# A two-layer kernel with mixture-of-experts: the convolution kernel built inside the routed stage instead of ahead of attention

### What is the reference?

```python
def reference(x, ...):
    xn = _layernorm(x)
    x = x + attention0(xn) + experts0(xn)      # layer 0
    xn = _layernorm(x)
    x = x + long_convolution(xn) + experts1(xn)  # layer 1
    return x

def attention0(xn):        # 16 heads of width 8, q and k normalised, gate from gelu(xn @ Wg1.T)
    ...
def experts0(xn):          # top 2 of 8 experts by softmax of relu(xn @ Wr1) @ Wr2, and a shared expert
    ...
def long_convolution(x):
    A = A_re + 1j * A_im                       # (128, 64)
    dt = jnp.exp(log_dt)
    dtA = A * dt[:, None]
    Ct = (C_re + 1j * C_im) * (jnp.exp(dtA) - 1.0) / A
    P = jnp.exp(dtA[:, :, None] * jnp.arange(L))
    K = 2.0 * jnp.einsum('hn,hnl->hl', Ct, P).real   # the convolution kernel: 128 channels x 256 lags
    y = causal convolution of x with K, per channel
    y = y + x * D
    ...                                        # gelu, projection, gated unit, layer norm
```

### What does the change do?

Where the convolution kernel is made.

The first stage keeps only the start of the powers (the exponentials, sines and cosines, and the inverse of |A|^2), in a new tile `seed`, which lives on. The doublings, the transposes, the products and the store go into `grouped`. There VectorE does one of 18 pieces after its own work in each of the steps 1 to 18; TensorE transposes two tiles in each of the steps 24 to 39 and makes two products in each of the steps 42 to 49, in the unused half of the bank of the step's rows; ScalarE copies the transposes, VectorE the products, and the skip term is now added in that copy. The store is issued on the queue that loads experts and rows, in step 58.

In the first stage the projection of the first batch's q and k now stands behind the transpose of the last router group, the second one behind the last router group, and on VectorE both batches' q and k are taken ahead of the choice of experts. Some tiles have places of their own now (`stackT`, `on`, `onT`, `oT`), others share (`xs` with `blank`, `out_bias`, `out1` and `w_out` with `seed`).

```diff
 # front, VectorE
             coefficients()
             measure(0)
-            begin_powers()
             for g in range(1, GROUPS):
                 measure(g)
                 normalise(g - 1)
             normalise(GROUPS - 1)
-            double(0)
-            double(1)
+            dve.wait_ge(sem["rows_loaded"], 48)
             take_qk(0)
             squares(0)
             seed(0)
-            double(2)
-            choose_first()
             take_qk(1)
             squares(1)
             seed(1)
-            double(3)
-            dve.engine_nop().then_inc(sem["pair"], 1)
+            choose_first()
             choose_two()
             unit(0)
...
 # front, TensorE
                 if g >= 2:
                     make_logits(g - 2)
+                if g == GROUPS - 1:
+                    pe.wait_ge(sem["loaded"], 32)
+                    project_qk(0)
+            project_qk(1)
             pe.wait_ge(sem["rows_loaded"], 48)
             pe.wait_ge(sem["xT_ready"], GROUPS)
             pe.wait_ge(sem["gelu_done"], GROUPS)
-            pe.wait_ge(sem["loaded"], 32)
-            project_qk(0)
             pe.matmul(ps[:, 0, 0:B], wg2[:, :], m["hsum"][:, :], start=True, stop=True).then_inc(sem["gate"], 1)
-            project_qk(1)
             project_qk(2)
-            for q in range(QUADS):
-                turn_pair(q)
             pe.wait_ge(sem["tri"], 1)
-            pe.wait_ge(sem["copied"], QUADS)
             count(pe, m, sem, chosen, ones16, COUNTS)
-            multiply(0)
-            multiply(1)
             turn_q(0)
-            multiply(2)
             turn_k(0)
-            multiply(3)
             project_v(0)
             score(0, 0)
...
             def score(b, p):
                 if p == 0:
                     pe.wait_ge(sem["k_taken"], b + 1)
-                if b == 0 and p == 0:
-                    pe.wait_ge(sem["product_out"], ROUNDS)
...
 # front, the queue of SyncE
-            store_kernel(sp)
-            sp.wait_ge(m["kernel_stored"], 16 * (1 + 8))
+            sp.wait_ge(m["kernel_stored"], 16)
             sp.wait_ge(sem["tabled"], 1)
...
 # grouped
+    FIRST_POWER, FIRST_TURN, FIRST_PRODUCT = 1, 24, 42
+        turned_pairs = lambda t: FIRST_TURN <= t < FIRST_TURN + LOW
+        multiplied = lambda t: FIRST_PRODUCT <= t < FIRST_PRODUCT + LOW // 2
...
 # grouped, SyncE
                 load_own(t)
                 if t + 2 < STEPS:
                     load_rows(t + 2)
+                if t == FIRST_PRODUCT + LOW:
+                    store_kernel()
+            sp.wait_ge(m["kernel_stored"], 16 * (1 + 8))
...
 # grouped, VectorE
+            def square(i):
+                c.did(tt(squares[:, :, :, :], steps[:, i], steps[:, i], ALU.mult))
+                c.link(stt(steps[:, i + 1, :, 1, :], steps[:, i, :, 0, :], 2.0, steps[:, i, :, 1, :], ALU.mult, ALU.mult))
+                c.link(tt(steps[:, i + 1, :, 0, :], squares[:, :, 0, :], squares[:, :, 1, :], ALU.subtract))
+
+            def times(i, part, turn):
+
+                n = 2 ** i
+                factor = steps[:, i, part, turn, :].unsqueeze(1).unsqueeze(1).broadcast_to([P, n, 2, NS])
+                to = cross[:, part, 0:n, :, :] if turn else pair[:, part, new(n), :, :]
+                c.link(tt(to, pair[:, part, known(n), :, :], factor, ALU.mult))
+
+            def joined(i, turn):
+
+                n = 2 ** i
+                to = pair[:, :, new(n), turn, :]
+                c.link(tt(to, to, cross[:, :, 0:n, 1 - turn, :], (ALU.subtract, ALU.add)[turn]))
+
+            def power(t, j):
+
+                k = t - FIRST_POWER
+                if k == 0:
+                    first_steps()
+                elif k == 1:
+                    divided()
+                elif k == 2:
+                    scaled()
+                elif 3 <= k < 12:
+                    i, piece = divmod(k - 3, 3)
+                    if piece == 0:
+                        square(i)
+                    elif piece == 1:
+                        times(i, 0, 0)
+                        times(i, 0, 1)
+                        times(i, 1, 0)
+                        times(i, 1, 1)
+                    else:
+                        joined(i, 0)
+                        joined(i, 1)
+                elif 12 <= k < 16:
+                    times(3, (k - 12) // 2, k % 2)
+                elif k == 16:
+                    joined(3, 0)
+                elif k == 17:
+                    joined(3, 1)
+                    dve.engine_nop().then_inc(sem["pair"], 1)
+
+            def take_product(t, j):
+
+                if multiplied(t):
+                    for k in range(2):
+                        g = 2 * (t - FIRST_PRODUCT) + k
+                        stt(product[:, g, :], ident, seed[:, S_SKIP + g:S_SKIP + g + 1],
+                            ps[:, 4 + j % 2, LOT + P * k:LOT + P * k + P], ALU.mult, ALU.add)\
+                            .then_inc(sem["product_out"], 1)
...
-            staggered([(take_x, 0), (put_y, 2), (weigh, 0)])
+            staggered([(take_x, 0), (take_product, 0), (put_y, 2), (weigh, 0), (power, 0)])
...
 # grouped, TensorE, ahead of the transposes of a step's rows
                 pe.wait_ge(sem["x_ready"], t + 1)
+                if FIRST_TURN + 2 <= t < FIRST_TURN + LOW + 2:
+                    pe.wait_ge(sem["pair_taken"], t - FIRST_TURN - 1)
+                if FIRST_PRODUCT + 2 <= t < FIRST_PRODUCT + LOW // 2 + 2:
+                    pe.wait_ge(sem["product_out"], 2 * (t - FIRST_PRODUCT - 1))
+                if turned_pairs(t):
+                    pe.wait_ge(sem["pair"], 1)
+                    for k in range(2):
+                        n = 2 * (t - FIRST_TURN) + k
+                        pe.transpose(ps[:, 4 + j % 2, LOT + P * k:LOT + P * k + P],
+                                     pair[:, n // LOW, n % LOW, :, :].rearrange("p c n -> p (c n)"), ident)
+                if multiplied(t):
+                    pe.wait_ge(sem["pair_taken"], LOW)
+                    for k in range(2):
+                        g = 2 * (t - FIRST_PRODUCT) + k
+                        lo, hi = (pairT[:, part, 8 * g:8 * g + 8, :].rearrange("p h i -> p (h i)") for part in range(2))
+                        pe.matmul(ps[:, 4 + j % 2, LOT + P * k:LOT + P * k + P], hi, lo, start=True, stop=True)
...
 # grouped, ScalarE
+            def take_pair(t, j):
+
+                if turned_pairs(t):
+                    act.wait_ge(sem["x_ready"], t + 3)
+                    n = 2 * (t - FIRST_TURN)
+                    act.copy(pairT[:, n // LOW, :, n % LOW:n % LOW + 2].rearrange("p h l -> p l h"),
+                             ps[:, 4 + j % 2, LOT:2 * LOT].rearrange("p (l h) -> p l h", l=2))\
+                        .then_inc(sem["pair_taken"], 1)
+
-            staggered([(activate, 0)])
+            staggered([(activate, 1), (take_pair, 0)])
```

More of the change, by code:

```diff
@@ L46 @@
 KPAD = P + T
+S_DT, S_SKIP = 4 * NS, 4 * NS + 1
+S_BASE = S_SKIP + LOW
+S_INV = S_BASE + 3 * 2 * NS
+S_END = S_INV + NS
 WCOLS = E + 2
@@ L181, in build @@
         m["pack0_loaded"] = ctx.enter_context(nc.semaphore("pack0_loaded"))
+        m["seed"] = sb("seed", [P, S_END])
         m["hsum"] = sb("hsum", [HG, B])
@@ L219, in sb @@
             return ctx.enter_context(nc.sbuf_tensor(name, shape, dt))
+        rates = m["seed"]
+        spread = rates[:, S_BASE:S_INV].rearrange("p (i b n) -> p i b n", i=3, b=2)
+        decay, phase, cosine = (spread[:, i, :, :] for i in range(3))
+        turns, scratch = sb("turns", [P, 2, NS]), sb("scratch", [P, 2, NS])
         packs = m["packs"][:, :, :].rearrange("p e n -> p (e n)")
[L222 to L241, removed]
+        n = TILES * E
+        z, below, mask1, mask2 = (packs[:, k * n:(k + 1) * n].rearrange("p (t e) -> p t e", e=E) for k in range(4))
+        hidden = packs[0:HG + R1 + 1, 4 * n:4 * n + 2 * GN].rearrange("p (u n) -> p u n", u=2)
+        junk = packs[0:HG, 4 * n + 2 * GN:4 * n + 2 * GN + 4 * T].rearrange("p (k t) -> p k t", t=T)
+        spare = packs[:, 4 * n + 2 * GN + 4 * T:4 * n + 2 * GN + 4 * T + 2 * n + (STEPS + HALF_LOTS) * E]
         dt1 = sb("dt1", [P, 1])
@@ L270, in front @@
         stack = sb("stack", [P, 2, 2 * H, 4, DK], F16)
-        halves16 = lambda t: t.bitcast(F16).rearrange("p (u g t) -> p u g t", u=2, g=4)
-        stackT = [halves16(begin[:, 0:4 * T]),
-                  halves16(m["blank"][:, :, :].rearrange("p j d -> p (j d)")[:, 0:4 * T])]
+        stackT = [sb("q_stackT", [P, 2, 4, T], F16), sb("k_stackT", [P, 2, 4, T], F16)]
         vext = sb("vext", [P, 2 * VB + VW])
-        oT = share[:, TILES * E:2 * TILES * E].rearrange("p (k t) -> p k t", t=T)
+        probs = sb("probs", [P, 4, 2, 2, T])
+        oT = sb("oT", [P, 2, T])
         rsum = sb("rsum", [P, H, 2])
-        on = begin[:, 4 * T:5 * T].rearrange("p (t d) -> p t d", d=D)
-        onT = begin[:, 5 * T:6 * T]
+        on = sb("on", [P, 2, D])
+        onT = sb("onT", [P, T])
```

(117 more changed lines are left out.)

54 lines of the change are left out of this document (10 added, 44 removed).

### What did one profiled run look like?

The page is one execution under the profiler, slowest core; times in us unless marked ns, Lnnn a source line. Parts: engine busy times, 40 slices in busy tenths (PEclk is TensorE's granted clock), DMA queues, the critical chain, the costliest instruction groups (busy, mean ns, idle before and its releaser), DMA issues. The chain is left out here.

```text
span 1212.2 us, 25575 instructions
## 1 busy us (share of the span) xinstructions
PE 1091.6 (90%) x9245; PEld 789.2 (65%) x9245; DVE 822.6 (68%) x2582; ACT 643.9 (53%) x1069; POOL 720.8 (59%) x902
## 2 busy tenths in 40 slices
PE   3938799999999985999999998999899998899994
PEld 2625355555555544999999995777566676667773
DVE  7987988888888842555445445888775488864442
ACT  3826477777777762444444444565442456543330
POOL 3353587777877862555555552433458477638886
PEclk9959899999999997999999999999999999999998
DMA  9900310000000015777777753212269012265543
GB/s 321 381 1 5 137 63 26 24 29 26 29 29 26 25 40 180 248 253 246 248 247 249 249 175 115 71 53 77 98 197 300 21 57 68 83 226 73 72 54 30
DMA packets 107641, 147.05 MB, mean 121 GB/s; under 512 B 13900, under 2 KB 85772, under 8 KB 107388
## 3 DMA queue, kind: packets, MB, share of 16 engines
q1 hardware_dynamic: 86880, 118.34, 29.2%
q0 software_dynamic: 19680, 26.04, 9.2%
q10 hardware_dynamic: 956, 1.04, 0.3%
HBM read 54.97 MB, written 46.02 MB: 83 GB/s over the span
## 5 line engine op out<-in xcount | busy, mean ns | idle before, releaser
L463 ACT ACTIVATE probs<-ps 128x1024 f32<-128x1024 f32 x256 | 254.5, 1025 | 89.1 <-PE ps L931 86.0
L1095 POOL DMA_INDIRECT slots<-rowbuf,slots x192 | 205.2, 1069 | 59.1 <-issue 36.6
L1224 POOL DMA_INDIRECT y<-slot_y,where x135 | 129.2, 957 | 141.4 <-DVE slot_y L1206 117.5
L1294 ACT ACTIVATE slot_h<-ps,own 128x256 f32<-128x256 f32 x300 | 115.5, 449 | 134.3 <-PE ps L1257 134.3
L950 PE MATMUL ps<-probs,vext 128*32 128x256 f32 x2048 | 137.6, 386 | 0.2 <-issue 0.2
L1257 PE MATMUL ps<-slot_x,own 128*128 128x256 f32 x600 | 131.7, 363 | 3.2 <-issue 3.0
L1269 PEld LDWEIGHTS ps<-own,slot_h 128*128 128x128 f32 x1080 | 131.1, 192 | 3.0
L1269 PE MATMUL ps<-own,slot_h 128*128 128x128 f32 x1080 | 132.5, 275 | 0.0
L1778 ACT ACTIVATE h<-ps,packs 128x512 f32<-128x512 f32 x128 | 85.5, 685 | 88.3 <-PE ps L1606 85.7
L1606 PE MATMUL ps<-xT,packs 128*128 128x512 f32 x256 | 119.7, 605 | 13.2 <-ACT h L1778 13.2
L1556 POOL DMA_INDIRECT out<-xT,where x64 | 99.0, 1547 | 22.6 <-issue 13.4
(11 more groups left out here) (319 smaller groups left out, 2175.5 us busy)
## 6 DMA issues: line engine op xcount, KB each, us to landing
own<-packs SPq DMA_DIRECT2D x75, 578.0 KB, 3.4
toeplitz<-conv_kernel SPq DMA_DIRECT2D x16, 1024.0 KB, 7.7
slots<-blank SPq DMA_DIRECT2D x25, 528.0 KB, 8.0
routed<-y SPq DMA_DIRECT2D x32, 256.0 KB, 3.2
slot_rows<-slots SPq DMA_DIRECT2D x60, 132.0 KB
packs<-in_experts SPq DMA_DIRECT2D x1, 4624.0 KB
packs<-in_experts SPq DMA_DIRECT2D x8, 578.0 KB, 6.3
xT<-slots SPq DMA_DIRECT2D x16, 264.0 KB, 2.8
```

Source lines behind the costliest of these rows:

```text
L463: act.activation(probs[:, p % 4, :, :, :].rearrange("p j k t -> p j (k t)"), ps[:, 2 * (p % 2):2 * (p % 2) + 2, :], ACT.Exp, scale=DK ** - ...
L1095: return pool.indirect_dma_start(m["slot_dram"][layer], bass.IndirectOffsetOnAxis(ap=where, axis=0), m["rowbuf"][:, tile, :], None)
L1224: pool.indirect_dma_start(m["y_dram"][layer], bass.IndirectOffsetOnAxis(ap=where[:, j, h:h + 1], axis=0), y[:, j, h, :], None).then_inc(se ...
L1294: ins = act.activation(hidden[:, j % 2, k, 0:n], ps[:, 2 * (j % 2) + k // 2, (k % 2) * n:(k % 2) * n + n], act_func, bias=own[:, j, P_BIAS ...
```

### What were the times without the change?

| what | value |
|---|---|
| time, median of 3 runs | 1215.16 us |
| profiled execution, its own time | 1213.96 us |
| profiled execution, span | 1212.2 us |
| TensorE busy, whole span | 1091.6 us (90%) |
| VectorE busy, whole span | 822.6 us (68%) |
| ScalarE busy, whole span | 643.9 us (53%) |
| 0 to 52 us: VectorE / TensorE busy | 44.50 / 32.61 us |
| 52 to 100 us: VectorE / TensorE busy, TensorE's granted clock | 39.62 / 27.47 us, 0.68 |
| 150 to 380 us (attention): TensorE / VectorE / ScalarE busy | 226.31 / 195.31 / 175.94 us |
| 440 to 700 us (routed experts): TensorE / VectorE / ScalarE busy, clock | 243.66 / 119.96 / 113.94 us, 0.97 |

### Faster or slower?

Faster: a run takes 0.62% less time than it did.

| what | before | after |
|---|---|---|
| time, median (5 runs each) | 1218.11 us | 1209.12 us (1206.17 to 1210.05) |
| ratio, 95% interval | | 0.9938 [0.9918, 0.9958] |
| span of the profiled execution | 1212.2 us | 1208.3 us |
| first score on TensorE | 105.85 us | 81.83 us |
| first multiplication of the routed stage | 469.14 us | 446.82 us |

The two medians differ by 9.0 us; by the ratio, which the text goes by, the change takes 7.5 us off some 1215 us (5 to 10 us). The table has the course of it: 24 us ahead at the first score, 22 us at the start of the routed stage, 8.5 us at its end, 4 us at the end of this pair of profiled executions.

The account below looks back on a forecast made before the run. VectorE was taken to set the pace until the first attention score, TensorE in attention and the routed stage. The sum -22 + 7 + 3 + 2 = -10 took 1215 to 1205 us, likeliest between 1196 and 1214 us.

Parts of the forecast that it names:

- two allowances: Routed stage: 3 us for pieces of the powers on VectorE that do not fit, 2 us for the store holding the queue.
- The other outcome that had been named: Routed stage: pieces on VectorE and ScalarE break the rhythm, 0.5 us or more in some 50 steps, 1225 us; slower by over 1%: 0.08.
- The gain ahead of attention: Before the first score: VectorE sheds 21.3 us of powers and two waits, about 7 us of waits stay; score some 22 us earlier.
- The waits of about 7 us: First stage: the first projection still comes behind the router's last groups, paced by TensorE, leaving waits of about 7 us together.
- the 4.5 us wait for the first q transposes: Before the first score: VectorE loses this 4.5 us wait, which stood behind the pair's transposes and products.
- TensorE's share of the give-back: Routed stage: 32 transposes and 16 products add 3.4 + 3.8 = 7.2 us on TensorE, with no gap to hide in.
- VectorE's share: Routed stage: room for 1.7 us a step; most pieces fit, the one with four multiplies (about 3 us) doesn't; 3 us allowed.
- The store: Routed stage: the store holds the queue that feeds the experts for 3.8 us once; 2 us allowed.

### Why was the prediction right on the time, and where its steps missed?

The prediction was 22 us gained ahead of attention, 7 + 3 + 2 us given back in the routed stage, so 1205 us, between 1196 and 1214 us. Measured were 1209.12 us, by the ratio 7.5 us less than before (0.9938 [0.9918, 0.9958]) where 10 us had been put. That the total is so near is in part luck: as told below, two allowances came out near their size for other reasons than those given, and losses that the sum did not have stand against a gain that was a little larger.

The main cause is what the sum said it was. Attention and everything behind it start earlier since VectorE no longer makes the powers ahead of the first score; more than half of that is paid back in the routed stage, 7 us of it because that stage has no room on TensorE. With the building left out there, and a copy of other weights in the place of the convolution kernel, the kernel took 1194.88 us, 20.4 us less than before (ratio 0.9832 [0.9811, 0.9852]); with it the gain is 7.5 us. The other outcome that had been named, a loss of 0.5 us or more in each of some 50 steps, did not come: ahead of the store two steps of the first profile lost that much, 0.69 and 0.67 us.

**The gain ahead of attention.** Predicted 22 us at the first score, measured 24.0 us in the first pair of profiles (105.85 to 81.83 us) and 22.1 us in the second (103.57 to 81.51 us). The powers were the right thing to count: with the projections put back in their old order the first score came at 84.08 us, so the earlier projections are worth some 2.2 us. The waits of about 7 us that had been allowed for behind the router were 5.4 and 0.8 us for the projections. One of the counted savings, the 4.5 us wait for the first q transposes, was in part an accident of the profile that it was read from: TensorE's granted clock stood at 0.50 there from 94.8 to 98.0 us, and in the second profile of the kernel before, at 1.00, the same wait was 2.40 us.

**TensorE's share of the give-back.** Predicted 7.2 us, measured 3.49 us for the transposes and 3.57 us for the products, 7.06 us. It holds because both were priced from start to start. The transpose's own row says 0.27 us, while two of them delay the next instruction by 0.22 us together. The Trainium skill, "TensorE: Matmul & The Clock Gate", Part 4: PE-mode transpose, gives about 275 ns for a 128 x 128 transpose in one kernel's context. The trace agrees with that as the length of one (0.27 us, here in float32), but an estimate by that page's figure, 32 times it, would have been 8.8 us for a cost of 3.49 us.

**VectorE's share.** Predicted 3 us, measured 2.4 us, but the step behind it missed, and the near size is luck. It held that most pieces fit and that the one with four multiplies of 512 columns would not. That piece took 2.87 us and cost one step 0.67 us; the rest of the 2.35 us came from ten smaller losses of 0.05 to 0.42 us, the larger ones behind half lots (lots of 128 rows). With the same pieces put ahead of the biased outputs instead of behind the weights, the steps lost 0.01 us. What mattered was that the piece stood directly ahead of the copy which TensorE needs next. The Trainium skill, "Perfetto Trace Analysis", Optimizing Scalar/DVE Operations, says that where VectorE is not saturated but causes bubbles on other engines, breaking up instructions may help. The trace shows such a case, 2.35 us lost with VectorE busy for 149.8 of 266 us, and here the order alone took the bubbles away. Steps 1 and 2 lost another 0.2 to 0.7 us with the building and gained 0.8 us without it; the sum did not have that, and no run shows the cause.

**The store.** Predicted 2 us for one hold-up of the queue. From step 57 on the kernel lost 3.7 and 2.2 us in two executions, 2.7 us with the projections in their old order, 2.5 us with the pieces of the powers put first, and 0.35 us, in one execution, when the store was issued behind the last load. So it costs 1.8 to 3.4 us, in part at once (the queue was held for 3.9 us, the expert's weights issued next landed at 659.04 us, and TensorE, after 1.13 us of standing, went on at 659.13 us) and in part some steps later, by a way that the runs do not show.

**What the sum did not have.** Two losses stand behind the changed code, one at the start of attention and one, in some executions, in the last stage. At the start of attention the windows over the first 10.2 us behind the first score are, in the two executions of the kernel before, the first with the 27 us ahead of it:

```profile
78.80:105.80 27.00, 17.91 (x118) 15.49 (x118) 21.09 (x36) 9.95 (x13) 11.38 (x19) 0.71 0.00 1
105.80:116.00 10.20, 8.64 (x116) 4.43 (x120) 9.79 (x28) 7.87 (x9) 3.94 (x12) 1.00 0.14 15
```

```profile
103.50:113.70 10.20, 8.66 (x116) 4.44 (x120) 9.79 (x29) 7.89 (x9) 3.98 (x12) 1.00 0.14 15
```

and in those of the kernel after, with the stretch ahead of its first score:

```profile
55.00:82.00 27.00, 11.69 (x59) 7.73 (x62) 23.48 (x50) 6.33 (x15) 12.27 (x29) 0.60 0.20 60
81.80:92.00 10.20, 9.09 (x97) 4.29 (x100) 9.03 (x26) 7.17 (x8) 3.92 (x13) 0.72 0.01 2
```

```profile
81.50:91.70 10.20, 9.09 (x76) 3.92 (x76) 8.17 (x24) 6.00 (x7) 2.98 (x11) 0.58 0.01 2
```

The columns are window, length, and busy time of TensorE, its weight loads, VectorE, ScalarE and GpSimd, then the granted clock. Before the change the transposes and products of the powers ran on TensorE ahead of the first score, TensorE worked 17.9 of 27 us, and the clock was at 1.00 (2.4 GHz) when the score came; without them TensorE worked 11.7 of 27 us, and the first scores ran partly at the lower level (1.2 GHz): 0.72 and 0.58 on average. From the first exponential to the third batch's first one the lead over the first profile of the kernel before fell from 23.8 to 21.9 us, and in the second execution from 24.1 to 21.6 us. Four further kernels that make no powers ahead of attention either (without the building, with the old order of the projections, with the store last, with the pieces of the powers put first) had 0.58 to 0.69 in this window and lost 2.0 to 3.0 us of their lead by the same exponential, while the second execution of the kernel before, at 1.00, lost none. So a loss of 2 to 3 us stands with the lower clock in all six executions, and none with 1.00; that the clock is its cause is argued from this and not shown, as no run took the lower clock away. The second execution lost another 2.2 us in batches 16 to 22, and that is unexplained. The last stage took 483.5 and 484.9 us instead of 479.0 and 479.7 us; with the same code as in the kernel after it took 479.6, 480.4, 482.0 and 482.9 us in those four. So the new code there does not by itself make it long, and the clock does not settle it, as it was 0.97 in six executions from 479.6 to 483.5 us; whether the change makes a long one likelier is open.

### What carries over to other kernels?

Work that is moved from one stage into another is worth its price where it was (here 22 to 24 us at the first score) less its price where it goes (12 to 14 us); in a stage without a gap on the engine that paces it, that second price is the full start-to-start time on that engine, and only the rest hides. Where the moved work goes to an engine with room, put it ahead of the wait of that engine and not ahead of the next thing the pacing engine needs: 2.35 us became 0.01 us. A store in a queue that feeds the pacing engine is better placed behind the last load, where nothing needs it sooner (2.2 to 3.7 us became 0.35 us, in one execution). And a wait that is to be counted as a saving is worth reading from two executions: one of 4.46 us here was 2.40 us in the second.

### What did the runs show of the hardware that was not expected?

- Work that was in the way also went with a higher clock behind it. With the 64 transposes and matmuls of the powers the first scores found the granted clock at 1.00 in both executions; without them it was 0.58 to 0.72 over the first 10.2 us, in six executions. That this work brought the clock up is argued from these rows.
- The routed stage repeats to 0.01 us: in two executions of the kernel before, and in the kernel without the building, the steps 3 to 66 differ by no more. Variation from execution to execution sits elsewhere, above all in the last stage (479.0 to 484.9 us).
